# Softmax row sums: from a PSUM bank of their own to a running sum on VectorE and a shared bank

### What is the reference?

```python
def attn(x):                                   # on layernorm(x), added to x
    q, k, v = heads(x @ Wq.T + bq), heads(x @ Wk.T + bk), heads(x @ Wv.T + bv)
    att = einsum('bhqd,bhkd->bhqk', q, k) * scale
    att = softmax(where(causal, att, -inf))    # divides by the row sums
    y = einsum('bhqk,bhkd->bhqd', att, v)
    return merge(y) @ Wp.T + bp
x = x + 0.5 * ffn(layernorm(x)); x = x + attn(layernorm(x)); x = x + 0.5 * ffn(layernorm(x))
```

### What does the change do?

VectorE keeps one running sum of all full quads of a unit in QSB: the first pair sum is written there, each later one goes to PSB and is added to QSB by a second instruction. TensorE sums QSB once, at the unit's first diagonal quad, then the diagonal quads themselves, with ONES in four column groups, two for each head. The result lies spread over the partitions in a shared bank, which ScalarE reads directly. The copy of D, SEL and its matmul are gone, and bank 5 joins the shared ones, which are three now. In the order, "bc" follows "oe" at once; the model's terms are adapted. The output bank has a semaphore (`p_ov`) of its own.

```diff
 def tensor_work(k):
     n = 0.42 * sum(step_cols(k)) if k < NQUAD else 0
     v = valued(k)
-    return 240 + n + 120 * bool(v) + 0.62 * sum(sum(step_cols(q)) for q in v)
+    d = [q for q in v if is_diag(q)]
+    w = sum(216 * QUADS[q][1] for q in d if is_first_diag(q)) + sum(0.42 * sum(step_cols(q)) for q in d)
+    return 240 + n + 120 * bool(v) + 0.42 * sum(sum(step_cols(q)) for q in v) + w
...
         if is_end(v):
-            out.append(("oe", QUADS[v][4]))
-            ends.append(QUADS[v][4])
+            u = QUADS[v][4]
+            out.extend([("oe", u), ("bc", u)])
+            stores.append([u, 3])
...
-                if ends:
-
-                    if not m and elapsed >= 2400 and (not free or elapsed + 4 * MATMUL >= need):
-                        spread()
-                        if free:
-                            step()
-                elif free and elapsed >= need and m not in (1, NDC - 1):
+                if free and elapsed >= need and m not in (1, NDC - 1):
...
-        _banks = (6, 7)
+        _banks = (5, 6, 7)
...
+    if _e[0] == "qd":
+        for _q in valued(_e[1]):
+            if is_first_diag(_q):
+                _e = ("bc", QUADS[_q][4])
...
             def sums(k):
-                e.wait_ge(v_ps, FULL[k + 1])
-                for h in range(2):
-                    for q in (k - 1, k):
-                        g = 2 * h + q % 2
-                        i = e.matmul(PS[32 * g:32 * g + 32, D_BANK, :], ONES[:, 0:32], PSB[:, FULL[q] % 4, h, :],
-                                     start=(QUADS[k - 1][3] == 0), stop=False)
-                i.then_inc(p_ds, 1)
+                s, c, hp, j, u = QUADS[k]
+                first = is_first_diag(k)
+                bank = sbank(("bc", u))
+                if first:
+                    bank_free(("bc", u))
+                    if c:
+                        e.wait_ge(v_qs, ADDS[u + 1])
+                        for g in range(4):
+                            i = e.matmul(bank[32 * g:32 * g + 32, :], ONES[:, 0:32], QSB[:, u % 2, g // 2, :],
+                                         start=True, stop=False)
+                        i.then_inc(p_ds, 1)
                 for m in range(2):
                     off = k_off(c, j + m)
-                    for h in range(2):
-
-                        g = 2 * h + (m if c else 0)
-                        i = e.matmul(PS[32 * g:32 * g + 32, D_BANK, off:512], ONES[:, 0:32],
-                                     ptile(k)[:, 2 * m + h, off:512],
-                                     start=(j == 0 and c == 0 and m == 0),
-                                     stop=(j + m >= end - (1 if c else 0)))
-                i.then_inc(p_pv, 1)
+                    for g in range(4):
+                        i = e.matmul(bank[32 * g:32 * g + 32, off:512], ONES[:, 0:32],
+                                     ptile(k)[:, 2 * m + g // 2, off:512],
+                                     start=(first and c == 0 and m == 0), stop=(not first and m == 1))
+                if first:
+                    i.then_inc(p_pv, 1)
+                else:
+                    was_filled(i, ("bc", u))
...
-                elif kind == "bc":
-                    u = en[1]
-                    bank_free(en)
-                    e.wait_ge(v_ds, u + 1)
-                    was_filled(e.matmul(sbank(en), SEL[:, 0 if u // HPN % 4 else 1, :], DSB[:, u % 2, :],
-                                        start=True, stop=True), en)
...
                 elif kind == "ps":
                     k = en[1]
                     e.wait_ge(a_ex, 2 * k + 2)
-                    if FULL[k] >= 4:
-                        e.wait_ge(p_ds, FULL[k] // 2 - 1)
                     p = ptile(k)
-                    e.tensor_tensor(PSB[:, FULL[k] % 4, :, :], p[:, 0:2, :], p[:, 2:4, :], ALU.add).then_inc(v_ps, 1)
+                    u = QUADS[k][4]
+                    if k == START[u]:
+                        if SUMMED[u] >= 2:
+                            e.wait_ge(p_ds, SUMMED[u] - 1)
+                        to = QSB[:, u % 2, :, :]
+                    else:
+                        if ADDS[u] + k - START[u] > 1:
+                            e.wait_ge(v_qs, ADDS[u] + k - START[u] - 1)
+                        to = PSB[:, :, :]
+                    e.tensor_tensor(to, p[:, 0:2, :], p[:, 2:4, :], ALU.add).then_inc(v_ps, 1)
+                    if k > START[u]:
+                        e.wait_ge(v_ps, FULL[k] + 1)
+                        e.tensor_tensor(QSB[:, u % 2, :, :], QSB[:, u % 2, :, :], PSB[:, :, :],
+                                        ALU.add).then_inc(v_qs, 1)
                 elif kind == "oe":
                     u = en[1]
-                    e.wait_ge(p_pv, START[u + 1])
+                    e.wait_ge(p_ov, u + 1)
                     if u >= 2:
                         e.wait_ge(g_ot, u - 1)
-                        filled(e, ("bc", u - 2))
-                    e.tensor_copy(DSB[:, u % 2, :], PS[:, D_BANK, :]).then_inc(v_ds, 1)
                     e.tensor_copy(OS[:, u % 2, :], PS[:, O_BANK, :]).then_inc(v_oe, 1)
```

### What does the profiler show before the change?

How to read it: one execution, slowest core, us unless ns; L and a number is a source line. 1 busy time by engine, 2 the same in 40 slices (tenths; PEclk the granted TensorE clock), 3 DMA queues, 4 the chain that set the end, 5 groups by cost and what they waited for, 6 DMA issues and landing times.

```text
span 1219.2 us, 29319 instructions; the slowest of 8 cores (1212.0 to 1219.2 us)
## 1 busy us (share of the span) xinstructions
PE 1126.6 (92%) x8654; PEld 435.2 (36%) x8654; DVE 831.9 (68%) x1431; ACT 740.9 (61%) x937; POOL 576.0 (47%) x794
## 2 busy tenths in 40 slices
PE   4789888998999999999999999999999999999997
PEld 2334333333333333333333333333333333333343
DVE  6674678777677677767756655568866676667665
ACT  3362134467577677767767556767777667777711
POOL 5633554257046415704541525735647281727352
PEclk9789999999999999999999999999999999999999
DMA  9989668597356548535553656746656766739142
GB/s 285 322 260 294 162 137 174 151 245 194 94 142 203 126 136 207 140 118 151 159 141 124 161 134 167 190 125 175 160 166 169 212 155 188 212 93 242 32 156 87
DMA packets 206766, 206.95 MB, mean 170 GB/s; under 512 B 127251, under 2 KB 171795, under 8 KB 206614
## 3 DMA queue, kind: packets, MB, share of 16 engines
q1 hardware_dynamic: 198560, 200.85, 60.3%
q10 hardware_dynamic: 8054, 4.25, 1.3%
HBM read 117.23 MB, written 66.85 MB: 151 GB/s over the span
## 4 chain that ended last, share of the span: by engine, by line
PE 69%; DVE 12%; issue 9%; ACT 4%; DMA 3%; SPq 1%; POOL 1%; DVEq 1%; ACTq 0%; POOLq 0%
PE PS L1132 44%; PE PS L1037 11%; PE PS L1060 8%; DVE BNS L1216 2%; PE PS L1083 2%; DVE PSB L1330 2%; ACT PT L1436 2%; PE PS L1071 1%; DVE QKS L1287 1%; PE PS L1200 1%; DVE VST L1298 1%; DMA ATT<-wte 1%; ACT ATT L1436 1%; DVE XN L1245 1%; DVE XC L1272 1%
## 5 line engine op out<-in xcount | busy, mean ns | idle before, releaser
L1436 ACT ACTIVATE PT<-PS,MB 128x1024 bf16<-128x1024 f32 (+3 forms) x428 | 401.6, 990 | 135.7 <-PE PS L1037 130.3
L882 POOL TENSOR_TENSOR SQ<-QKS 128x256 bf16<-128x256 bf16 x256 | 179.3, 722 | 215.4 <-DVE QKS L1287 182.4
L1132 PE MATMUL PS<-XT,WQKV 128*128 128x512 bf16 x1024 | 243.1, 383 | 9.7 <-DVE QKS L1287 7.4
L1132 PE MATMUL PS<-WF,XT 128*128 128x512 bf16 x1024 | 248.3, 387 | 2.9 <-DVE VST L1298 1.2
L896 POOL TENSOR_TENSOR OTT<-OS,RR 128x256 bf16<-128x256 f32 x124 | 95.9, 793 | 293.8 <-ACT RR L1447 293.8
L1436 ACT ACTIVATE ATT<-PS,MB 128x1024 bf16<-128x1024 f32 x212 | 193.8, 966 | 61.0 <-PE PS L1037 59.2
L1037 PE MATMUL PS<-ATT 64*128 64x512 bf16 (+3 forms) x1280 | 186.0, 350 | 9.4 <-ACT PT L1436 5.5
L852 POOL TENSOR_TENSOR XC<-XC,BF 128x256 f32<-128x256 f32 x192 | 146.6, 794 | 54.0 <-DVE XN L1245 54.0
L1132 PEld LDWEIGHTS PS<-XT,WQKV 128*128 128x128 bf16 x1024 | 92.2, 98 | 140.5 <-issue 45.4
L1132 PEld LDWEIGHTS PS<-WF,XT 128*128 128x128 bf16 x1024 | 92.9, 99 | 134.6 <-issue 42.4
L1132 PE MATMUL PS<-WQKV,XT 128*128 128x512 bf16 x512 | 123.9, 382 | 8.8 <-DVE VST L1298 7.3
(11 more groups left out here) (111 smaller groups left out, 1165.9 us busy)
## 6 DMA issues: line engine op xcount, KB each, us to landing
XC<-x SPq DMA_DIRECT2D x30, 512.0 KB, 7.4
x1d<-XC SPq DMA_DIRECT2D x30, 512.0 KB, 5.2
XC<-x1d SPq DMA_DIRECT2D x18, 512.0 KB, 7.7
out<-XC SPq DMA_DIRECT2D x18, 512.0 KB, 3.6
ATT<-qd SPq DMA_DIRECT2D x64, 128.0 KB, 3.5
ATT<-kd SPq DMA_DIRECT2D x16, 512.0 KB, 5.2
ATT<-vd SPq DMA_DIRECT2D x16, 512.0 KB, 5.8
od<-OTT SPq DMA_DIRECT2D x62, 128.0 KB, 3.4
```

What stands on the lines that cost most here:

```text
L882: i = e.tensor_tensor(SQ[:, m % 8, f], q[:, f], q[:, f], ALU.mult)
L1132: m = e.matmul(sbank(en), a, b, start=(dc == 0), stop=(dc == DCN - 1))
L1436: e.activation(ptile(k)[:, 2 * m:2 * m + 2, off:512], PS[:, S_BANK + 2 * m:S_BANK + 2 * m + 2, off:512], AF.Exp, bias=MB[:, u // HPN, hp % ...
```

### How long did it take before?

| | before |
|---|---|
| time, median of 3 runs | 1221.32 us |
| profiled execution, its time / span of its slowest core | 1220.76 / 1219.2 us |
| TensorE busy (page, part 1) | 1126.6 us, 92% |
| VectorE busy | 831.9 us, 68% |
| ScalarE busy | 740.9 us, 61% |
| GpSimd busy | 576.0 us, 47% |
| chain that ended last, by engine | PE 69%, DVE 12%, issue 9%, ACT 4% |
| stretch 450 to 600 us, busy of 150 | PE 145.85, DVE 107.03, ACT 108.99 |

### What was predicted before the run?

TensorE was taken to bound the kernel (145.85 of 150 us busy between 450 and 600). 35 to 40 us off it, less 12 us or so for VectorE's load, left some 24 us: 1197 us, range 1180 to 1218.

### Did it help?

Run time went up by 1.7%.

The changed kernel takes 1245.0 us, median of four runs, against 1222.32 us for the kernel before, also the median of four; the ratio of the two is 1.0168, with a 95% interval from 1.0114 to 1.0222. It is slower by about 1.7%. (One of the four runs, 1349.72 us, had a die at a lower clock; the ratio leaves it out, and the median of the other three is 1244.08 us.)

The account below looks back on a forecast made before the run.

Parts of the forecast that it names:

- VectorE's queue delaying masks and evictions: In units of six full quads, VectorE's queue would at times delay evictions and masks; priced at 12 us or so.
- 906 us in all: VectorE's busy time after 144 further adds (118 us) less the DSB copies (44.1 us), up from 832; 74% of the span.
- a third of the gain [...], 12 us or so: Deduction from TensorE's gain for VectorE's queue delays and a shared bank held until ScalarE's logarithm; leaves some 24 us.
- The strongest way to the other side: Two chained VectorE adds delay ScalarE, then TensorE, half a microsecond in 192 full steps: near 1240 us; slower: chance 0.15.
- 35 to 40 us off TensorE: Total TensorE gain from fewer pair-sum groups, no SEL matmuls and half the bank wait, less costlier diagonal sums.
- 11 us for 48 fewer groups of matmuls over pair sums: On TensorE, 48 groups of four matmuls remain of 96, each about 0.23 us: 11 us saved.
- 20 us for the 64 matmuls with SEL: On TensorE, 64 SEL matmuls vanish, each delaying the next scores by 0.31 us: 20 us saved.
- 10 us of waits for shared banks: Half of the SEL matmuls' 20.6 us wait counted as gained, since a diagonal's first sum waits among three banks.
- a few us for the diagonal sums: On TensorE, diagonal sums become eight matmuls for four, in column groups running side by side: a few us more.

### Why was the prediction wrong?

It forecast 1197 us (1180 to 1218), faster; the kernel takes 1245.0 us, slower by 1.7%.

**The main cause is the 120.6 us of extra adds on VectorE.** They cost 36 us by the medians, 34 by the ratios to the kernel before: without them, and with the list, the banks and TensorE's work left as they were, the changed kernel took 1208.94 us instead of 1245.0 (ratios 0.9892 and 1.0168). The same 144 adds, put into the kernel before with their result unused, cost 34 us there (1256.52 against 1222.8). The prediction had this mechanism, VectorE's queue delaying masks and evictions, and also its load: 906 us in all, 84% in the units of six full quads (measured: 912.2, and 128.03 of the 150 us between 450 and 600, which is 85%). The step that failed is the price of that load. The prediction took back "a third of the gain [...], 12 us or so", a share of another term that no row stood for; it was about three times as much.

**How some 35 us come about.** Between the profiles with and without the adds the span differs by 34.4 us: TensorE is idle 26.7 us longer (121.1 against 94.4) and busy 7.7 us longer with the same instructions (1123.3 against 1115.6). Of the idle time, 19.1 us are waits for the masks of diagonal quads (25.5 against 6.4; on all eight cores 24.6 to 26.9 against 5.5 to 6.4) and 6.0 us waits for ScalarE. The longer busy time goes with the granted clock, 0.971 against 0.979 on the slowest cores; the prediction had no term for the clock. A mask sets the keys behind a query to zero, and TensorE's multiplication by V waits for it; in VectorE's queue it stands behind normalisations, pair sums and adds. Most of the waits for masks, 17.8 of the 25.5 us, lie between 450 and 600 us (3.4) and behind 900 us (14.4), where VectorE is busiest. Stretches of the changed kernel (busy us of PE, PEld, DVE, ACT, POOL, then the granted clock, the DMA share and GB/s):

```profile
450.00:600.00 150.00, 141.60 (x1142) 51.72 (x1139) 128.03 (x200) 106.26 (x123) 68.88 (x87) 1.00 0.57 163
...
900.00:1050.00 150.00, 138.91 (x1162) 51.61 (x1161) 122.02 (x196) 101.20 (x118) 94.32 (x112) 0.98 0.63 183
1050.00:1200.00 150.00, 139.70 (x1133) 53.08 (x1132) 125.27 (x200) 94.79 (x110) 87.53 (x108) 0.99 0.53 149
```

Without the adds VectorE is busy for 107.61, 107.55 and 103.64 us of these stretches, and the waits for masks in them are 1.8 us. The load counts for more than the place: with every add issued one place later, behind the next pair sum or the first mask, the kernel still took 1240.85 us. In the kernel before, the unused adds cost as much by another mix: of 36.3 us between the profiles 23.8 are idle time (9.9 for masks, 4.4 for evictions of products) and 12.5 longer busy time, at a clock of 0.978 against 0.987.

**The strongest way to the other side** that the prediction gave was right in its direction: two chained adds ahead of what TensorE needs, "near 1240 us". Its path was off. Pair sums that hold up the next exponential showed little: ScalarE waited 9.1 us for them in all, 6.0 before. The masks took that part. Nor does the figure follow from its own terms: half a microsecond in each of 192 steps is 96 us, which with the forecast gain of 35 to 40 us taken off ends near 1280 us. That 1240 lies near the measured 1245.0 is luck. A chance of 0.15 was too little for a change that puts 74 us net on an engine already behind many of TensorE's waits: 55.0 us of TensorE's waits were for VectorE in the kernel before.

**The gain was mis-sized too.** 35 to 40 us off TensorE were forecast: 11 us for 48 fewer groups of matmuls over pair sums, 20 us for the 64 matmuls with SEL, and 10 us of waits for shared banks, less a few us for the diagonal sums. Without the adds 13.9 us were measured. Three things were off:

- The diagonal sums were to cost "a few us more" with eight matmuls for four. Timelines of TensorE, before and then after, each with the sum of a first diagonal quad (ONES) and what follows it:

```profile
534.32 0.39 PE L1071 MATMUL PS<-ATT,ONES 128*32 128x512 bf16 x4
534.64 1.47 PE L1132 MATMUL PS<-WF,XT 128*128 128x512 bf16 x6
```

```profile
387.78 0.40 PE L1083 MATMUL PS<-QSB,ONES 128*32 128x512 bf16 x4
...
388.00 0.56 PE L1089 MATMUL PS<-PT,ONES 128*32 128x512 bf16 x8
...
388.49 1.04 PE L1141 MATMUL PS<-XT,WQKV 128*128 128x512 bf16 x4
```

From start to start the old four take 0.32 us and the new eight 0.49: the old four had a column group each, the new eight need every column group twice. The second diagonal quad goes from 0.21 to 0.27 (536.75 to 536.96 before, 390.17 to 390.44 after). That is 0.23 us for each of 48 units, 11 us in all, as much as the halved sums of pair sums give (387.78 to 388.00 is 0.22 us a group, and 48 groups fewer are again 11 us). What is left of TensorE's gain, by the rows, is the 20 us of SEL's matmuls.

- Half of the old wait for a shared bank, 10 us, was counted as gained. Of its 20.6 us only 0.3 are left, and the products' waits for evictions fell by 8.7 us (from 16.3 to 7.6 with the adds), but new waits came in the same measure: without the adds TensorE is still idle for 94.4 us, and was for 92.6 before.

- The largest new wait comes from the list, which the prediction did not look at. "bc" no longer takes a turn of its own, and by the two lists the steps of the second sequence run up to twelve quads ahead of the old order. The reload of a chunk's attention output, which is stored to DRAM and loaded back for the projection, then stands on the DMA queue behind loads that wait for a unit's end; without the adds TensorE stood still for it for 10.1 us once, and with only that reload moved up the kernel without the adds took 1201.28 us instead of 1208.94. The rest is in smaller waits, the largest 7.6 us for the logarithm that frees the shared bank, 7.0 for GpSimd's squares of the queries and keys and 5.2 for transposes by DMA; they were read from the trace and not tried one by one, so what each costs stays open.

The old list is no way out: the changed kernel in the old order took 1250.61 us, and waited 25.4 us for that logarithm instead of 7.6. In this kernel, then, a bank that is held over two steps needs steps that follow each other soon.

### What carries over to other kernels?

Moving work from the busiest engine to one with spare time is priced by what stands in that engine's queue and who waits for it, not by its share of the span: here 121 us more on an engine that was 68% busy cost some 35 us, against some 20 us of work taken from TensorE (11 and 20 less 11, by the rows). Before such a move, put the new load alone into the old kernel and time it; those 144 unused adds would have shown at once that they cost as much (34 us) as the whole gain that was forecast (35 to 40 us). And when a change alters the order of the list, look on every in-order queue for what has come to stand behind a wait.

### What did the runs show of the hardware?

GpSimd's elementwise work was slower beside VectorE's adds: its bias adds (XC) took 839 ns each with them and 791 without, 847 against 794 when the unused adds were put into the kernel before, and its busy time went from 569.6 to 601.7 us with the same instructions. The groups by shape on POOL, of the changed kernel with and then without the adds:

```profile
L857 POOL TENSOR_TENSOR XC<-XC,BF 128x256 f32<-128x256 f32 x192 | 155.3, 839 | 73.0 <-DVE XN L1245 73.0
```

```profile
L856 POOL TENSOR_TENSOR XC<-XC,BF 128x256 f32<-128x256 f32 x192 | 146.0, 791 | 72.2 <-DVE XN L1244 72.2
```

The Trainium skill, page "GPSIMD Engine Reference", section "1. Specifications", states that GpSimd shares its SBUF interfaces with VectorE and names contention with VectorE instructions that have two SBUF inputs, as these adds do; the rows agree. Little of the loss came directly this way: TensorE waited 8.1 us for GpSimd with the adds and 7.0 us without.
